# A LayerNorm, gates and convolution pipeline: constant products ahead of the data, variances a product later, weights split beside the bases, late softmax behind the convolutions

**Trace summary.** One profiled execution on the slowest core, in us unless ns is written; L12 is line 12 of the kernel. 1 busy time (PEld: TensorE's weight loads), 2 busy tenths in 40 slices (PEclk: granted clock), 3 DMA queues, 4 the chain that ended last, 5 costly groups with the idle time before them and its releaser, 6 DMA issues.

```text
span 997.8 us, 15717 instructions
## 1 busy us (share of the span) xinstructions
PE 959.8 (96%) x6108; PEld 713.8 (72%) x6108; DVE 507.4 (51%) x841; ACT 426.6 (43%) x756; POOL 401.4 (40%) x324
## 2 busy tenths in 40 slices
PE   7999999999999799999999999999999999999996
PEld 5777878777777688788778878878887877533331
DVE  6144444478545610454466256257154468759451
ACT  6144444464552542444444244234232232467553
POOL 1124242435651113535352352342023278668632
PEclk9899999999999999999999999999999999999999
DMA  8550908286345225418300300200024976724521
GB/s 287 199 203 1 184 34 176 61 151 170 127 138 153 92 43 162 139 64 302 120 11 12 106 2 21 106 1 22 29 81 157 265 264 235 272 92 127 175 79 63
DMA packets 74919, 122.87 MB, mean 123 GB/s; under 512 B 29143, under 2 KB 38359, under 8 KB 70878
## 3 DMA queue, kind: packets, MB, share of 16 engines
q1 hardware_dynamic: 68686, 104.93, 35.0%
q0 software_dynamic: 5120, 16.78, 4.9%
q10 hardware_dynamic: 1040, 0.16, 0.1%
HBM read 79.36 MB, written 42.50 MB: 122 GB/s over the span
## 4 chain that ended last, share of the span: by engine, by line
PE 79%; DVE 5%; POOL 5%; issue 4%; ACT 3%; DMA 2%; SPq 0%; POOLq 0%; ACTq 0%; DVEq 0%
PE bank L333 20%; PE bank L334 19%; PE bank L335 19%; PE bank L1848 6%; PE bank L1857 6%; POOL vacc L369 2%; DMA stage<-w_proj 2%; POOL wf_l L327 2%; DVE yr_l L1197 2%; PE bank L1600 2%; DVE sq L414 1%; ACT sq L419 1%; PE bank L1730 1%; PE bank L435 1%; ACT yr_h L857 1%
## 5 line engine op out<-in xcount | busy, mean ns | idle before, releaser
L369 POOL TENSOR_TENSOR vacc<-vacc,sq 128x512 f32<-128x512 f32 x72 | 96.8, 1344 | 41.6 <-ACT sq L419 28.3
L333 PE MATMUL bank<-xa_h,wp_h 128*128 128x512 f32 x256 | 104.1, 406 | 7.1 <-DVE xa_l L1148 7.1
L333 PE MATMUL bank<-cv_h,wf_h 128*128 128x512 f32 x256 | 104.9, 410 | 4.1 <-DVE lg L1212 2.4
L334 PE MATMUL bank<-xa_l,wp_h 128*128 128x512 f32 x256 | 101.8, 398 | 0.0
L335 PE MATMUL bank<-xa_h,wp_l 128*128 128x512 f32 x256 | 101.7, 397 | 0.0
L334 PE MATMUL bank<-cv_l,wf_h 128*128 128x512 f32 x256 | 100.5, 393 | 0.0
L335 PE MATMUL bank<-cv_h,wf_l 128*128 128x512 f32 x256 | 100.4, 392 | 0.0
L1129 ACT ACTIVATE gt<-bank 128x512 f32<-128x512 f32 x128 | 66.2, 602 | 54.1 <-PE bank L1848 54.0
L735 POOL TENSOR_TENSOR fo<-fo,res 128x512 f32<-128x512 f32 x32 | 42.3, 1337 | 112.6 <-ACT fo L881 69.6
L1848 PE MATMUL bank<-dd,up_f 64*128 64x512 f32 x256 | 64.9, 625 | 0.4 <-ACT gt L1129 0.4
L397 POOL TENSOR_TENSOR acc<-acc,ho 128x512 f32<-128x512 f32 x24 | 34.2, 1424 | 72.4 <-ACT ho L852 70.1
(11 more groups left out here) (178 smaller groups left out, 2173.7 us busy)
## 6 DMA issues: line engine op xcount, KB each, us to landing
xs<-x_t SPq DMA_DIRECT2D x32, 256.0 KB, 6.2
h_s<-ho SPq DMA_DIRECT2D x8, 1024.0 KB, 5.0
res<-h_s SPq DMA_DIRECT2D x32, 256.0 KB, 3.6
h_s<-fo SPq DMA_DIRECT2D x32, 256.0 KB, 2.4
dc<-h_s SPq DMA_DIRECT2D x4, 2048.0 KB, 8.9
h<-h_s SPq DMA_DIRECT2D x8, 1024.0 KB, 8.1
h_s<-h SPq DMA_DIRECT2D x8, 1024.0 KB, 5.3
band_s<-zero SPq DMA_DIRECT2D x4, 1072.0 KB, 8.5
```

What stands on the lines that cost most here:

```text
L333: pe.matmul(o, wh, xh, start=start, stop=False)
L334: pe.matmul(o, wh, xl, start=False, stop=False)
L369: g.tensor_tensor(vacc[:, :], t[:, 0, :] if k == 1 else vacc[:, :], t[:, at, :], ALU.add).then_inc(ln_vac, 1)
```

**Timings so far.**

| what | value |
|---|---|
| time, median of three (lowest, highest) | 996.25 us (995.29, 996.93) |
| the profiled execution: its time, its span | 1000.3 us, 997.8 us |
| TensorE, VectorE, ScalarE, GpSimd busy | 96%, 51%, 43%, 40% |
| chain of waits, TensorE's share of the span | 79% |
| granted TensorE clock, mean | 0.987 |
| starts of the first matmuls, 8.09 to 9.37 us | 0.43 us apart |
| starts of matmuls from 10.60 us on | 0.23 us apart |
| TensorE's first matmul | at 7.07 us |

**Computes.**

```python
h = xf @ W_proj + b_proj
y = _layernorm(h, ln_g, ln_b)
w = softmax((y @ W_wgen + b_wgen).reshape(B, T, HEADS, 5), axis=-1)
taps = jnp.stack([yp[:, k:k + T] for k in range(5)], axis=0)   # yp: y padded by 4 in front
conv = jnp.einsum('kbthr,bthk->bthr', taps, w)
out = h + relu(conv @ W_ff + b_ff)
```

**Change tried.** Twelve matmuls of the constant `mean_w` with itself, whose result nobody reads, stand ahead of TensorE's first product. In block 0 the gate weights' products go from behind product (1, 0) to behind (1, 2); in blocks 1 to 3 the variance goes from (1, 3) to (1, 4) and the turn of the logits from (1, 4) to (1, 5). The first four units of the feed-forward weights are copied by ScalarE between the bases of chunk 0, and subtracted by GpSimd as the turns free their place. The last chunk's mean is taken after convolution 7 and not 3. For the late gates, the copy out of the bank stands in the midst of the scaling of chunk 2, and the softmax behind the convolutions of that step; SyncE issues two residual loads ahead of the store that needs it.

```diff
@@ -578,11 +578,11 @@
                 if c == 1:
                     b_load(2)
                     band_load(2)
+                res_load(c, 0)
+                res_load(c, 1)
                 if c == 2:
                     band_skew(3)
                     band_load(3)
-                res_load(c, 0)
-                res_load(c, 1)
                 for m in range(KB):
                     if c == CH - 1:
                         for u in {4: range(U_V, U_QK), 6: range(U_QK, U_QK + 2), 7: range(U_QK + 2, U_QK + 4)}.get(m, ()):
@@ -725,8 +725,11 @@
                 ln_var_pool(g, c)
             a_sum(CH - 1, range(1, KB))
 
-            g.wait_ge(at_mm, 8)
             for u in range(U_FF, U_V):
+                if u < U_FF + 4:
+                    g.wait_ge(yt_mm, 2 * (u - U_FF) + 2)
+                elif u == U_FF + 4:
+                    g.wait_ge(at_mm, 8)
                 unit_lo(g, u)
 
             def b_add(c, m):
@@ -917,8 +920,11 @@
                 for k in range(KB - 1 if c + 1 < CH else 0):
                     a_high(c + 1, k)
                 if c == CH - 1:
+                    act.wait_ge(a_lo, KB * CH)
                     for k in range(KB):
                         y_base(0, k)
+                        if k % 2 == 0:
+                            unit_hi(act, U_FF + k // 2)
                 a_evac(c, A_GROUPS[2])
                 if c + 1 < CH:
                     a_high(c + 1, KB - 1)
@@ -926,17 +932,13 @@
             act.wait_ge(const_ld, 32)
             for c in range(CH):
                 a_step(c)
-            act.wait_ge(a_lo, KB * CH)
-            for u in range(U_FF, U_FF + 4):
-                unit_hi(act, u)
             for h in range(CONV_HEADS + 1):
                 if h < CONV_HEADS:
                     turn_evac(0, h)
                 if h > 0:
                     conv_high(0, h - 1)
-                if h == MEAN_AFTER + 2:
-                    act.wait_ge(ln_mean, CH)
-                    act.activation(mean3[:, :], bank[MEAN_BANK][:, :], ACT.Copy).then_inc(mean3_ok, 1)
+            act.wait_ge(ln_mean, CH)
+            act.activation(mean3[:, :], bank[MEAN_BANK][:, :], ACT.Copy).then_inc(mean3_ok, 1)
             for i in range(2):
                 act.wait_ge(a_st[i], 16 * CH)
             for u in range(U_FF + 4, U_FF + 8):
@@ -989,7 +991,6 @@
                     gate_logits(CH - 1)
                     for k in range(2, KB):
                         y_base(2, k)
-                    gate_exp(CH - 1)
                 if not ahead:
                     c_std(0)
                     for k in range(KB):
@@ -1010,6 +1011,8 @@
                     if first and h < CONV_HEADS:
                         ln_square_act(act, CH - 1, h, db_late[:, LATE_ORDER[h], :])
                 ff_relu(c, 7)
+                if c == 1:
+                    gate_exp(CH - 1)
 
             for c in range(CH - 1):
                 b_step(c, True)
@@ -1184,9 +1187,11 @@
                 v.scalar_tensor_tensor(out=db[n][:, k, :], in0=db[n][:, k, :], scalar=vec[:, LN_G + k:LN_G + k + 1],
                                        in1=rt[:, :], op0=ALU.mult, op1=ALU.mult).then_inc(y_scaled, 1)
 
-            def y_prep(n):
+            def y_prep(n, beside=None):
                 y_center(n, 0)
                 for k in range(KB):
+                    if beside and k == 4:
+                        beside()
                     if k + 1 < KB:
                         y_center(n, k + 1)
                     y_scale(n, k)
@@ -1199,9 +1204,11 @@
 
             def gates(n):
 
+                gates_copy(n)
+                gates_softmax(n)
+
+            def gates_copy(n):
                 since(v, lgt_mm, n, 1, 1)
-                since(v, skewed, n - 1, 32, 32)
-                per = [P, UNITS, TAPS]
                 tiled = lg5[:, :, :].rearrange("p (h t) k -> p t h k", t=TILES)
                 turned = bank[7][:, 0:TILES * LOGITS].rearrange("p (t h k) -> p t h k", t=TILES, h=CONV_HEADS)
                 if n < CH - 1:
@@ -1210,6 +1217,11 @@
                                     .to_broadcast([P, TILES, CONV_HEADS, TAPS]), ALU.mult).then_inc(sm5, 1)
                 else:
                     v.tensor_copy(tiled, turned).then_inc(sm5, 1)
+
+            def gates_softmax(n):
+                since(v, skewed, n - 1, 32, 32)
+                per = [P, UNITS, TAPS]
+                tiled = lg5[:, :, :].rearrange("p (h t) k -> p t h k", t=TILES)
                 since(v, sm5, n, 8, 1)
                 v.wait_ge(wg_lo, 2)
                 v.tensor_tensor(tiled, tiled, c_bc[:, :].rearrange("p (h k) -> p h k", k=TAPS).unsqueeze(1)
@@ -1280,13 +1292,14 @@
                         if k > 0:
                             y_low(CH - 1, k - 1, db_late)
                     y_low(CH - 1, KB - 1, db_late)
-                    y_prep(2)
-                    gates(CH - 1)
+                    y_prep(2, lambda: gates_copy(CH - 1))
                 for h in range(CONV_HEADS + 1):
                     if h < CONV_HEADS:
                         band_evac(c + 1, h)
                     if h > 0:
                         conv_low(c + 1, h - 1)
+                if c == 1:
+                    gates_softmax(CH - 1)
 
             for c in range(CH - 1):
                 b_step(c)
@@ -1494,6 +1507,10 @@
                 if g == 2 and k < KB - 1:
                     mm.then_inc(a_used, 1)
 
+            pe.wait_ge(masks_ok, 2)
+            for i in range(WARM):
+                pe.matmul(bank[WARM_BANK][:, 0:P], mean_w[:, :], mean_w[:, :], start=True, stop=True)
+
             def gate_weights():
 
                 pe.wait_ge(wg_ok, 16 + KB)
@@ -1517,7 +1534,7 @@
                             pe.wait_ge(wg_lo, 2)
                         a_group(c, g, k)
                         if c == 0:
-                            if (g, k) == (1, 0):
+                            if (g, k) == (1, 2):
                                 gate_weights()
                             if (g, k) == (1, 6):
                                 gate_bias()
@@ -1527,9 +1544,9 @@
                         if (g, k) == (0, 2):
                             pe.wait_ge(a_ev, 8 * c)
                             stat_mean_pe(pe, c - 1)
-                        if (g, k) == (1, 3):
+                        if (g, k) == (1, 4):
                             stat_var_pe(pe, c - 1, c - 1)
-                        if (g, k) == (1, 4):
+                        if (g, k) == (1, 5):
                             gate_turn(c - 1)
 
             def gate_block(n, k):
@@ -1882,7 +1899,7 @@
 
 YT_BANKS, AT_BANK, CV_BANKS = (0, 2), 1, ((3, 4), (6, 7))
 
-MEAN_AFTER, MEAN_BANK = 3, 5
+MEAN_AFTER, MEAN_BANK = 7, 5
 LATE_ORDER = (0, 2, 4, 6, 1, 3, 5, 7)
 
 
@@ -1896,6 +1913,8 @@
 CENTERS = ({0: (0, 1), 1: (2, 3), 2: (4, 5), 3: (6, 7)},
            {8: (0, 1), 9: (2, 3), 10: (4, 5), 11: (6, 7)})
 VAR_AT, FF_VAR_BANK = (6, 14), 7
+
+WARM, WARM_BANK = 12, 7
 
 RAW = 9
```

**Estimate beforehand.** TensorE, busy 96% of the span, was taken as the bound, with gains from its gaps and half-clock stretches. Terms of about 4, 3.5, 2 and 2.5 us were summed to 12, less 1: 985 us, range 980.5 to 990.5.

**After the run.** Run time stayed within half a per cent, down by 0.45%.

The changed kernel takes 992.02 us (median of five runs, 990.47 to 992.88) against 996.93 us (five runs, 995.29 to 1000.16) for the kernel before on the same chip: a ratio of 0.9955, 95% interval 0.9934 to 0.9975. It is faster, but by 4.9 us and not by 11, and it lies above the range.

The account below looks back on a forecast made before the run.

Parts of the forecast that it names:

- the start: Start of the projection: the 1.2 us wait of the gate weights' product and half clock behind it go; about 4 us together.
- the variances: Projection, blocks 1 to 3: a product later covers the longest wait for GpSimd, and clock worth 1.7 us returns; 3.5 us.
- the weights: Feed-forward weights: ScalarE's four copies leave the path to the first turned block, waits for remainders mostly go; 2 us for both.
- the late gates: TensorE's waits for the copy and first band evacuation, 5 us: about 2 come back, perhaps 1 of clock; 2.5 us.
- take the slow first matmuls on themselves: Ahead of the data: the twelve added matmuls absorb the slow first matmuls, about 1.3 us.
- The later centring takes back what ScalarE's four copies free: Before the first turned block: centring on VectorE, 2 us later, eats most of the 2.18 us of copies removed.
- The sum: Whole kernel: gains of 12 us, less 1 for what later waits swallow, giving 985 us.
- the prediction's strongest way to the other side: Variances' delay reaches the first turned block, clock falls elsewhere, mean delays feed-forward: 6 us lost, 3 won, 999 us; slower 0.06.
- Waits for the remainders, 1.6 us, go: Feed-forward: GpSimd does four remainders during the convolutions, so TensorE's 1.6 us of waits for them should mostly go.
- The 1 us of clock: Late gates: perhaps 1 us from higher clock, beside about 2 us of waits recovered.
- the clock terms: Projection: half clock over 4 us at the start, worth 2.0 us, and 0.58 after the first variance wait, worth 1.7 us.

**Why the prediction was wrong.**

The direction was right; the size was not. The prediction said 985 us, from 12 us of gains less 1; the kernel went from 996.93 to 992.02 us, 4.9 us less. The gains were looked for in the projection (stage A: the start, the variances) and in the feed-forward stage (the weights, the late gates).

**The main cause.** TensorE's instructions come in blocks of 16 KB, each by a DMA packet, and a break between two blocks can make it stand. Each of the twelve added matmuls is two entries of TensorE's timeline, so they move every later break 24 entries earlier in the program, and one break now falls 8 entries before the end of chunk 0's last convolution. The convolutions use a block up fast: 124 matmul entries and their weight loads from 216.74 to 221.05 us, in 4.3 us. The next block came later, and TensorE stood for 3.20 us. Behind that the clock was at its lower level, 1.2 GHz: the mean's two matmuls took 2.07 us where they took 1.13 before, the windows from 221 to 231 us show a granted 0.67 and 0.64 where before had 1.00, and the first feed-forward matmuls began 0.42 us apart and not 0.23. With the twelve matmuls of 128 columns made three of 512, the same columns in fewer instructions, the kernel took 986.60 us (5.4 us less; 4.4 us less by the spans of the two traces), had no pause there and kept 1.00 in those windows; with nine matmuls of one column beside those three, which brings the number of instructions back, it took 991.70 us, and the pause was 2.91 us, at the same matmul. The loads of weights that the change sends out earlier were the rival: with the first four units split where they had been, only one such load was out, by 0.1 us, when the block's packet began, and the pause was still 2.65 us and the time 991.80 us. One more wait ahead of the loads moved the first by 2.0 us and left the pause at 2.93 us, which says little. How much of the pause comes from other DMA traffic is open: the packet took 1.36 us where the one before it took 0.92.

**The step that failed** is the one that took the twelve matmuls as work that only fills idle time before the data ("take the slow first matmuls on themselves"). Their columns did. Their instructions did not, and the prediction had no term for them. The trace of the kernel before had the sign: in the fifth convolution a pause of 1.11 us put down to "issue", after 30 of 32 entries. Counting 24 entries back from there, two on for the mean that leaves this place, and 124 on for one block would have shown where the breaks go. The size could be estimated too: the packet of the following block ran from 232.17 to 233.52 us, so with some 1.4 us from packet's end to matmul, as at the break before it, the block was usable 7.3 us after the break at 227.66, and a block's worth of convolutions takes 4.3 us: a pause of some 3 us.

Point by point, with the traces of the kernel before and of the changed kernel:

- *Start, 4 us forecast.* The mean of chunk 0 came at 60.65 us in place of 66.49: 5.8 us. The first products began 0.23 us apart from the second on, the wait for the gate weights went, and the clock stayed at 1.00 from 28 to 39 us. Undersized: besides 4 us at 0.50, the 4 us behind them had run at 0.71, another 1.2 us, and the wait of 1.2 us was not in the sum in full.
- *Variances, 3.5 us forecast.* From the mean of chunk 0 to the convolutions' first turn the lead grew from 5.8 to 11.0 us: 5.1 us, of which 2.8 in the first block, the one that had lost clock. The three edits of this stage alone took 991.91 us against 996.09, so 4.2 us of time. Its trace has a lead of 10.8 us at the first turn (204.50), 8.7 at the first convolution (210.52), ahead of which TensorE stood 3.7 us, and 6.0 at the first feed-forward product (225.84): the convolutions ran in part at half clock (0.58 over 209 to 213 us), and TensorE stood 1.22 us in the last one.
- *The later centring takes back what ScalarE's four copies free.* Right: from the first turn to the first convolution it is 4.5 us (204.29 to 208.77) where it was 4.0. With the copies put back it is 6.1 us, so they were worth 1.6. With them gone TensorE waited 2.1 us there for an evacuation behind the bases. The clock then fell to 0.86 over 204 to 216 us, 1.7 us more. The sum had no term for that; only the prediction's strongest way to the other side named a clock that falls after other pauses.
- *Waits for the remainders, 1.6 us, go.* They went. But with the units split where they had been the kernel took 991.80 us, no more than the changed kernel, so this edit's worth in time is not shown beside the pause.
- *Late gates, 2.5 us.* From the first turn of chunk 2 to its first convolution it was 8.25 us and is 6.18 us: 2.1 us, and the wait that ended it was for ScalarE's ReLU, as forecast. The 1 us of clock did not come: over the 6 us from the first convolution on the clock was 0.72 in both.
- *The sum.* With the pause out, the time comes near it: 986.60 against 996.09 us is 9.5 us, where 11 were forecast. That is partly luck. In the traces that kernel is 12.9 us of span ahead of the one before: the first two terms gave 3.4 us more than forecast, and the 2 us for the weights are about 0.5 by the first convolution of chunk 1. And the yardstick was off: the clock terms, 2.0 and 1.7 us, were read from one execution that took 1000.3 us, 4.1 us over the median, at a mean granted clock of 0.987. The median of 22 runs of the kernel before is 0.991; over 996 us the difference is an estimated 4 us that a median run did not have to win back. The five runs of the changed kernel have 0.984 to 0.987, the six with the wide matmuls 0.987 to 0.993 (median 0.990). Which stretches run at half clock in a median run isn't shown.

The gains also depend on each other. Stage A's edits with the wide matmuls took 991.81 us, no better than with the twelve (991.91): the feed-forward started 2.9 us earlier but then waited for remainders (0.8 us) and a ReLU (1.8 us, 0.6 with the twelve), since GpSimd began the remainders only 1.3 us earlier (221.42 and 222.75 us). Only with the edits of the feed-forward stage too did the time fall to 986.60.

**What to carry to other kernels.**

An instruction costs more than its engine time: where a stretch of many small matmuls used a block of instructions up in 4 us, the break behind it cost 1.2 to 3.2 us, while among 512-column products it cost 0.4 and 0.6 us. So look in the timeline for a run of equal matmuls that is split with an idle time "issue", count how many instructions a change puts ahead of it, and see where the split goes; filler work in few wide instructions moves the breaks less (986.60 us with three, 992.02 with twelve), but it pays only where the moved break would hurt: with stage A's edits alone both forms took 992 us. And read clock terms from more than one execution, or take them off when the profiled one is slower than the median and its mean granted clock lower.

**What the runs showed of the hardware.**

- The next block of instructions became usable 2.4 to 2.8 us after its packet began and 1.3 to 1.5 us after it ended, at all twelve breaks in or just behind chunk 0's convolutions at which TensorE stood, in eight kernels: packet from 221.50 to 222.85 us and matmul at 224.25 in the changed kernel, 225.26 to 226.18 and 227.66 in the kernel before. What fills the rest was not tried.
- From one such break to the next matmul behind the following one it was 7.2 to 7.5 us where TensorE had stood at the first: 216.74 to 224.25 us in the changed kernel, 217.12 to 224.35 with one wait more ahead of the loads, 217.82 to 225.04 with the small matmuls added, 217.42 to 224.66 with the wide ones. It is no fixed time: where the first break was crossed without a pause it was 5.6 us (stage A alone) and 6.9 us (units split where they were), the crossing counted in entries. What sets off the packet isn't shown.
- Spread: it does not go with the break. With the break inside the last convolution the runs of one kernel lay 2.1 to 6.7 us apart, without it 3.0 us (wide matmuls) and 6.5 us (stage A alone with them).
- A pause does not by itself lower the clock. Before, TensorE stood 2.2 us ahead of the first convolution and kept a granted 1.00; after, it stood 2.1 us there and had 0.86 over 204 to 216 us.
